# Group 0's inverse rms by Ln and Exp, null arguments one head at a time, and clearings in halves

**Profile.** The page is one execution under the profiler, slowest core; times in us unless marked ns, Lnnn a source line. Parts: engine busy times, 40 slices in busy tenths (PEclk is TensorE's granted clock), DMA queues, the critical chain, the costliest instruction groups (busy, mean ns, idle before and its releaser), DMA issues.

```text
span 467.7 us, 11767 instructions
## 1 busy us (share of the span) xinstructions
PE 431.0 (92%) x4719; PEld 322.4 (69%) x4719; DVE 400.2 (86%) x841; ACT 341.3 (73%) x431; POOL 324.1 (69%) x193
## 2 busy tenths in 40 slices
PE   3888989999999999999999999999999979998574
PEld 3755557667777777777777777777777767777454
DVE  5649889988998999999999999999899999875753
ACT  2446845888777698987877998889777977895332
POOL 1133638676777897777779987778988999885210
PEclk9769999999999999999999999999999999999767
DMA  8904787999999999999999999999999999994000
GB/s 267 365 2 90 148 168 136 185 183 170 170 178 186 192 177 197 179 193 195 203 189 193 202 207 200 198 207 210 203 198 201 201 182 170 193 193 60 1 1 24
DMA packets 276750, 79.71 MB, mean 170 GB/s; under 512 B 267431, under 2 KB 274392, under 8 KB 276312
## 3 DMA queue, kind: packets, MB, share of 16 engines
q1 hardware_dynamic: 274696, 76.87, 90.8%
q10 hardware_dynamic: 2000, 2.10, 1.4%
HBM read 11.58 MB, written 0.26 MB: 25 GB/s over the span
## 4 chain that ended last, share of the span: by engine, by line
PE 67%; DVE 21%; DMA 6%; issue 3%; ACT 1%; POOL 1%; ACTq 0%; DVEq 0%
PE ps L1276 65%; DVE mx L882 6%; DMA ring<-pl 5%; DVE cs L860 2%; DMA cs<-in_Wkv 2%; DVE absorb L732 1%; PE ps L1362 1%; POOL pl L365 1%; DVE pnull L893 1%; PE ps L1311 1%; DVE den L907 1%; DVE y L915 1%; DVE osb L900 1%; DVE absorb L924 1%; DVE rden L909 1%
## 5 line engine op out<-in xcount | busy, mean ns | idle before, releaser
L365 POOL TENSOR_TENSOR pl<-pw,ph 128x1024 f16<-128x1024 f32 x128 | 271.0, 2138 | 87.0 <-ACT ph L529 61.8
L520 ACT ACTIVATE pw<-ps,negm 128x1024 f32<-128x1024 f32 x128 | 135.5, 1110 | 71.8 <-DVE negm L886 71.7
L1276 PE MATMUL ps<-ring,cs 128*128 128x128 f16 x3072 | 182.7, 219 | 0.3 <-DMA ring<-pl 0.3
L1276 PEld LDWEIGHTS ps<-ring,cs 128*128 128x128 f16 x3072 | 176.9, 98 | 2.3 <-issue 0.6
L882 DVE TENSOR_REDUCE mx<-ps 128x1 f32<-128x1024 f32 x128 | 153.6, 1219 | 14.1 <-PE ps L1276 11.7
L1276 PE MATMUL ps<-cs,qh 128*128 128x512 f16 x512 | 144.1, 383 | 4.0 <-ACT pw L520 1.7
L529 ACT ACTIVATE ph<-pw 128x1024 f16<-128x1024 f32 x128 | 128.0, 1054 | 2.8 <-DMA ring<-ph 2.8
L1276 PEld LDWEIGHTS ps<-cs,qh 128*128 128x128 f16 x512 | 48.1, 99 | 55.9 <-issue 10.1
L1276 PE MATMUL ps<-cs,ql 128*128 128x512 f16 x256 | 77.4, 384 | 0.0
L1276 PEld LDWEIGHTS ps<-cs,ql 128*128 128x128 f16 x256 | 25.3, 99 | 31.0 <-issue 1.4
L1276 PEld LDWEIGHTS ps<-wvo,osb 128*128 128x128 f32 x128 | 23.4, 190 | 16.1 <-DVE osb L900 8.4
(11 more groups left out here) (212 smaller groups left out, 398.1 us busy)
## 6 DMA issues: line engine op xcount, KB each, us to landing
cx<-in_ctx SPq DMA_DIRECT2D x3, 1024.0 KB, 12.9
cx<-in_w SPq DMA_DIRECT2D x8, 256.0 KB, 3.2
cs<-in_w SPq DMA_DIRECT2D x8, 256.0 KB, 3.8
cx<-in_ctx SPq DMA_DIRECT2D x2, 512.0 KB, 7.4
cs<-in_Wkv ACTq DMA_DIRECT2D x2, 512.0 KB, 9.1
ring<-ph SPq DMA_TRANSPOSE x64, 4.8
ring<-pl SPq DMA_TRANSPOSE x64, 4.9
cs<-in_Wo ACTq DMA_DIRECT2D x1, 512.0 KB, 13.0
```

Source lines behind the costliest of these rows:

```text
L365: G.tensor_tensor(pl[:, i % 2, keys], pw[:, unit % 4, :], ph[:, i % 2, keys], ALU.subtract).then_inc(S("pl_ready"), 1)
L520: A.activation(pw[:, unit % 4, :], region(unit), ACT.Exp, bias=negm[:, i:i + 1]).then_inc(S("p32_ready"), 1)
L1276: return T.matmul(o, a, b_, start=start, stop=stop, **k)
```

**Timings so far.**

| what | value |
|---|---|
| median of 3 runs | 469.51 us (467.02 to 473.1) |
| profiled execution | 469.47 us, span 467.7 us |
| granted clock, mean | 0.96 |
| PE busy | 431.0 us (92%) |
| DVE busy | 400.2 us (86%) |
| ACT busy | 341.3 us (73%) |
| POOL busy | 324.1 us (69%) |

**Reference program.**

```python
x = x + xattn(layernorm(x), ctx)     # softmax over 2048 keys + one null key, 16 heads of 64
x = x + attn(layernorm(x))
x = x + ffn(layernorm(x))            # 8 experts, gelu
# in attn, B=4, 16 heads of 8:
def rmsnorm(x, w):
    var = mean(square(x), axis=-1)
    return x * rsqrt(var + eps) * w
q = rope(rmsnorm(q)); k = rope(rmsnorm(k))
pattern = square(q @ k.T / 8) * causal
z = pattern @ v
```

**Modification.** GpSimd clears `st_flat` in two halves in the turns of heads 52 and 55 and `vz` in two halves in those of 56 and 57 (before: `vz` whole in 55, `st_flat` whole in 56); its last four weight splits move from heads 52, 57, 58 and 59 to heads 58, 59, 60 and 62. ScalarE loads one table set that holds both Ln and Exp, and takes group 0's inverse root as exp(-0.5 ln(v / 8 + eps)), so VectorE leaves out the reciprocal of that group; groups 1 and 2 keep the square root. VectorE subtracts the null arguments by four instructions of one column instead of one of four columns.

```diff
--- before.py
+++ after.py
@@ -412,7 +412,7 @@
                 G.affine_select(out=pv, in_=pv, compare_op=ALU.is_ge, fill=0.0, base=0,
                                 pattern=[[0, 8], [1, P]], channel_multiplier=-1).then_inc(S("cut_gp"), 1)
 
-            LOW_WEIGHTS_GP = (31, 32, 36, 37, 47, 48, 49, 50, 52, 57, 58, 59)
+            LOW_WEIGHTS_GP = (31, 32, 36, 37, 47, 48, 49, 50, 58, 59, 60, 62)
             for i in range(NHEADS):
                 low_parts(i)
                 for b, when in ROOTS.items():
@@ -430,11 +430,13 @@
                     cross_part(0)
                 elif i == 54:
                     norm_rs("x1", 1, 1e-5)
-                elif i == 55:
+                if i in (52, 55):
                     gp.wait_ge(S("o_mm"), 3 * H)
-                    G.memset(vz, 0.0).then_inc(S("vz_clear"), 1)
-                elif i == 56:
-                    G.memset(st_flat, 0.0).then_inc(S("st_clear"), 1)
+                    half = (52, 55).index(i)
+                    G.memset(st_flat[:, 1024 * half:1024 * half + 1024], 0.0).then_inc(S("st_clear"), 1)
+                elif i in (56, 57):
+                    half = i - 56
+                    G.memset(vz[:, 1024 * half:1024 * half + 1024], 0.0).then_inc(S("vz_clear"), 1)
                 elif i == 61:
                     cross_part(1)
 
@@ -502,6 +504,8 @@
                          ACT.Copy).then_inc(S("turn0_act"), 1)
             A.activation(absorb4[:, 0, 1:, 1:P], even[:, 1:, 1:P], ACT.Copy).then_inc(S("absorb_rest"), 1)
             A.activation(absorb4[:, 1, 1:, 1:P], odd[:, 1:, 1:P], ACT.Copy).then_inc(S("absorb_rest"), 1)
+            A.preload_act_table_set("natural_log_exp_and_others").then_inc(S("exp_set"), 1)
+            act.wait_ge(S("exp_set"), 1)
             A.activation(exp_warm[:, :], eps[:, 0:1], ACT.Exp).then_inc(S("exp_warm"), 1)
             query_hi(1, 4, 1)
 
@@ -530,7 +534,7 @@
 
             def null_exps(g):
 
-                act.wait_ge(S("null_arg"), g + 1)
+                act.wait_ge(S("null_arg"), 4 * g + 4)
                 A.activation(pnull[:, 4 * g:4 * g + 4], pnull[:, 4 * g:4 * g + 4], ACT.Exp).then_inc(S("pnull"), 1)
 
             def norm_tiles(b, t0, t1):
@@ -592,6 +596,14 @@
                 v = rms[:, columns(g, 2 * H2)]
                 A.activation(v, v, ACT.Sqrt, bias=eps[:, 2:3], scale=1.0 / D2).then_inc(S("rms_sd"), 1)
 
+            def one_over_rms(g):
+
+                act.wait_ge(S("rms_var"), g + 1)
+                v = rms[:, columns(g, 2 * H2)]
+                A.activation(v, v, ACT.Ln, bias=eps[:, 2:3], scale=1.0 / D2).then_inc(S("rms_ln"), 1)
+                act.wait_ge(S("rms_ln"), 1)
+                A.activation(v, v, ACT.Exp, scale=-0.5).then_inc(S("rms_sd"), 1)
+
             def second_copies(g):
                 act.wait_ge(S("st_hi"), g + 1)
                 b2 = columns(g, 1)
@@ -601,7 +613,7 @@
             def values(g):
 
                 act.wait_ge(S("val_ready"), g + 1)
-                act.wait_ge(S("vz_clear"), 1)
+                act.wait_ge(S("vz_clear"), 2)
                 b2 = columns(g, 1)
                 vz5 = vz.rearrange("p (b g x) -> p b g x", b=B, g=4)
                 v5 = val.rearrange("p (b g j d) -> p b g j d", b=B, g=4, d=D2)
@@ -644,7 +656,7 @@
                 if i == 53:
                     squares_of(0)
                 elif i == 56:
-                    root_rms(0)
+                    one_over_rms(0)
                 elif i == 59:
                     values(0)
                 elif i == 60:
@@ -889,8 +901,9 @@
             def null_args(g):
 
                 dve.wait_ge(S("m_ready"), 4 * g + 4)
-                heads = slice(4 * g, 4 * g + 4)
-                V.tensor_tensor(pnull[:, heads], negm[:, heads], nneg[:, heads], ALU.subtract).then_inc(S("null_arg"), 1)
+                for h in range(4 * g, 4 * g + 4):
+                    V.tensor_scalar(pnull[:, h:h + 1], negm[:, h:h + 1], nneg[:, h:h + 1], None,
+                                    op0=ALU.subtract).then_inc(S("null_arg"), 1)
 
             def sum_out(h):
 
@@ -1006,7 +1019,8 @@
                 rr = rotated(g)
                 r = rms[:, columns(g, 2 * H2)]
                 dve.wait_ge(S("rms_sd"), g + 1)
-                step(V.reciprocal(r, r))
+                if g:
+                    step(V.reciprocal(r, r))
                 settle()
                 dve.wait_ge(S("crossed"), g + 1)
                 step(V.tensor_tensor(rr, rr, r.unsqueeze(2).to_broadcast(list(rr.shape)), ALU.mult))
@@ -1014,7 +1028,7 @@
 
             def rope_high(g):
 
-                dve.wait_ge(S("st_clear"), 1)
+                dve.wait_ge(S("st_clear"), 2)
                 V.tensor_copy(st.rearrange("p b s h c -> p (b s h) c")[:, columns(g, 2 * H2), 0:D2],
                               rotated(g)).then_inc(S("st_hi"), 1)
 
```

**After the run.** The edit saved 0.55% of the run time.

The changed kernel took 465.62 us (median of 20 runs, 461.78 to 468.35), the kernel before 469.09 us (median of 20 runs, 464.92 to 473.1). The ratio is 0.9945 with a 95% interval of 0.9924 to 0.9967, which is 2.6 us less (1.5 to 3.6, times 469.09 us). The medians lie 3.5 us apart; this text goes by the ratio, which is taken over the runs in the fast state alone. The profiled execution of after took 465.58 us with a span of 463.9 us, against 467.7 us before. One pair of traces thus differs by 3.8 us, more than the runs do; the surplus is not to be explained.

The account below looks back on a forecast made before the run. The prediction took TensorE to bound the kernel from about 60 us to the last head. Its terms 0.9 + 0.5 + 0.5 gave 1.9 us, from 469.5 to 467.6 us, with a range of 464.5 to 470.5 us.

Parts of the forecast that it names:

- The first term: Turn of head 56: VectorE's normalisation ends about 0.9 us earlier, TensorE's wait shrinks from 2.75 to about 1.85 us.
- The term for the tail: After the last head: null arguments lie on the chain, where they took 1.37 us; 0.5 us come back.
- a way to the other side: Close to the end: moved weight splits push the last low parts and shut VectorE out more often; 471.5 us.
- The term for the early turns: Early turns, where VectorE leads: some 0.5 us more may come back from the null arguments.
- In the middle this is hidden behind TensorE: Middle of the kernel: the 0.8 us from four one-column null arguments is hidden behind TensorE.
- The zero for ScalarE's two table loads: Around group 0's root: the loads go but were hidden by ScalarE's 2.21 us wait for VectorE's maximum; gain zero.

**Why the prediction was right, and for the wrong reason.**

The forecast was 467.6 us, 1.9 us less, within 464.5 to 470.5 us; measured were 465.62 us and 2.6 us less (1.5 to 3.6). The way, the size and the range held. The split of the sum did not: of its terms of 0.9, 0.5 and 0.5 us, only the last, for the early turns, stands for a gain that the full change kept. That the sum came near is luck.

The main cause: the null arguments, by an operation that doesn't wait for GpSimd. With that part alone the kernel took 0.9936 of the time before (0.9897 to 0.9974); the rest of the change without it took 1.0003 (0.9970 to 1.0035). At head 3, where TensorE waits for queries that VectorE splits, the one subtraction had lasted 1.98 us, until GpSimd's instruction ended; the four new ones take 0.58 us, and from there every later head starts 1.40 us earlier. Four instructions of the old two-tensor form, one for each head, took 2.18 us there and gained nothing (1.0026, interval 0.9998 to 1.0054), so the form gains and not the split. The 1.40 us are not the whole gain: with the four instructions for heads 0 to 3 alone the median was 466.41 us, for all heads 465.07 us, for the kernel before in that series 467.47 us.

- The first term said: in the turn of head 56 a normalisation on VectorE ends with GpSimd's clearing, half a clearing lets it end 0.9 us earlier, and TensorE waits less. It had the right mechanism and size: TensorE's wait fell from 2.75 to 1.86 us. It is not a gain of the kernel, though. The clearings and moved weight splits alone gave a ratio of 1.0027 (0.9992 to 1.0062): in their trace the wait at head 56 is 1.1 us shorter and the one at the last head 1.4 us longer (2.09 for 0.69 us), and behind the longer one TensorE's clock fell, which made the next 74 matmuls 1.5 us longer (5.38 for 3.84 us).
- The term for the tail, 0.5 us for shorter null arguments after the last head, was half right. They fell from 1.37 to 0.57 us, 0.8 us. But the next two-tensor sum rose from 0.41 to 1.49 us, until GpSimd's low parts ended, and took that back. The prediction had named a way to the other side, 471.5 us: weight splits moved close to the end shut VectorE out. With the clearings and splits alone that is to be seen, since the sum ended just behind the last moved split (418.46 and 418.19 us). In the full change the sum did not wait for that split; TensorE's wait there is 0.96 us, against 0.69 before and 0.29 with the null arguments alone, where 0.4 us of the term came back. Which part of the change made it longer isn't shown. It came true in kind and small, some 1.4 us of waiting without the new null arguments and 0.7 with them.
- The term for the early turns, 0.5 us, was the one mis-sized: it is 1.40 us. The prediction took it from a mean of 1155 ns and from the line's rounded 1% of the chain. That 1% would be 4.7 us, and how 0.5 us come out of it was not worked out. It did not read the first of the sixteen instructions by itself, and it read TensorE's row as nine tenths in every slice but one, though the slice from 58 to 70 us had an 8: the wait of 2.00 us at 62.30 us. The one on the path was among the longest, 1.98 us, since it began just behind the start of GpSimd's second subtraction.
- "In the middle this is hidden behind TensorE", said of the null arguments, holds from head 4 to 34 (174.8 and 174.7 us). From head 34 to 50 VectorE is busy for 90.3 of 93.4 us, and there the claim fails in some executions: in two of the six traces without the new null arguments those of heads 40 to 43 took 2.0 to 2.1 us, TensorE waited 2.2 to 2.5 us behind them and lost its full clock for a stretch. Those two took 95.0 and 94.6 us from head 34 to 50, the other four 92.4 to 93.4, the two with all null arguments changed 91.9 and 92.0 us. How much of the gain comes from here stays open; the 1.3 us between the medians with heads 0 to 3 alone and with all heads are the best estimate.
- What the prediction left out is TensorE's clock: it priced a wait at its length. The trace before had full clock behind its 2.75 us wait at head 56; three other traces with that wait (2.59 to 2.76 us) had not, and took 43.8 to 43.9 us from head 56 to 63 for 42.6.
- The zero for ScalarE's two table loads was right. With the root alone they vanish, ScalarE's wait for the maximum grows from 2.21 to 4.55 us, and the ratio is 1.0034 (1.0002 to 1.0066).

The Trainium skill's page "SBUF — State Buffer", in its section "Who interferes with whom", says that a VectorE instruction with two inputs in SBUF contends with a GpSimd instruction that reads SBUF, while one with a single SBUF input outside the two-port modes does not. If a column given as the scalar is not counted as an input, which is this text's reading, the four-column subtraction must by that rule wait for GpSimd's low parts and the one with a column as its scalar need not; this case's traces agree, with 1.98 and 2.18 us for the two-tensor form and 201 to 215 ns for all 64 of the other.

**What to carry to other kernels.**

Where GpSimd works all the time, the price of a tiny two-tensor VectorE instruction can be the rest of GpSimd's instruction: the four-column subtraction took 0.15 us at the least in these traces and 2.4 at the most. Look for two-tensor operations of a few columns on the path, and write them with one column as the scalar, even if that takes four instructions for one; the minimum, median and maximum of a group show such waits, its mean hides them. Idle time of GpSimd is room that VectorE uses: work moved into a gap of 1.3 us near the end took back there what it had freed elsewhere. A wait of TensorE can cost more than its length: look at the granted clock behind it. And when a small part of a change is to be told from nothing, run the two kernels that differ by it against each other, not each against the kernel before. Read the term that carries a sum at its own place on the chain, not from a share of the page.

**What the runs showed of the hardware.**

A VectorE instruction that waits for GpSimd can miss the seam between two GpSimd instructions. The normalisation in the turn of head 56 before began at 372.47 us; GpSimd went from its subtraction to the clearing at 374.48 us, and the normalisation still ended only at 376.36 us, with the clearing (376.27). In the kernel with one-column subtractions by the two-tensor form, the same normalisation began at 372.75 us, after the start of the clearing (372.22 to 374.02 us), and took 1.35 us, and TensorE's wait was 0.63 us in place of 2.75. It ended with the clearing in all three kernels looked at here (376.36 and 376.27; 372.15 and 372.07 with half a clearing; 374.10 and 374.02 us), so a clearing, which reads nothing, held that normalisation too.

With nothing in its way a two-tensor instruction of one column took 147 ns (median), the one with a column as its scalar 203 ns.

TensorE's clock can fall behind a wait. From head 4 to just behind the last head's maxima the eight traces have eight waits of TensorE of over 2 us, 2.09 to 2.76 us long; behind seven of them the granted clock fell from 1.00 to 0.50 for a stretch, and behind the one of 2.75 us in the trace before it did not. The same 74 matmuls took 3.84 us at full clock and 5.38 and 5.43 us with such a stretch (granted clock 0.68 and 0.69 in the mean). At head 3 it fell behind one of four waits of 1.99 to 2.20 us.
